# A selective-scan block between two quantised layers: a spread-out schedule, and POOL adding product pairs ahead of TensorE

**Profiler page.** One profiled execution on the slowest core, in us unless ns is written; L12 is line 12 of the kernel. 1 busy time (PEld: TensorE's weight loads), 2 busy tenths in 40 slices (PEclk: granted clock), 3 DMA queues, 4 the chain that ended last, 5 costly groups with the idle time before them and its releaser, 6 DMA issues. The chain is left out here.

```text
span 4776.7 us, 37547 instructions
## 1 busy us (share of the span) xinstructions
PE 3991.7 (84%) x9232; PEld 1700.7 (36%) x9232; DVE 4298.0 (90%) x3568; ACT 2855.6 (60%) x5589; POOL 3521.1 (74%) x3194
## 2 busy tenths in 40 slices
PE   4678797978989798897978989797897978879676
PEld 1233343433334243343434334343343433334232
DVE  3499999899999999989999998989999999999995
ACT  1466666656665666666656666666666666666552
POOL 2286968778686786968778686886868778696784
PEclk8889898989999899998989999898998989999898
DMA  2302012120121212012121211212012120211200
GB/s 57 111 24 98 25 42 91 38 100 27 59 72 42 95 31 100 27 40 91 40 98 31 79 48 47 91 36 98 29 36 96 40 93 31 92 39 40 78 18 13
DMA packets 123337, 279.79 MB, mean 59 GB/s; under 512 B 20576, under 2 KB 20576, under 8 KB 123120
## 3 DMA queue, kind: packets, MB, share of 16 engines
q1 hardware_dynamic: 123120, 277.41, 17.6%
HBM read 242.72 MB, written 34.64 MB: 58 GB/s over the span
## 5 line engine op out<-in xcount | busy, mean ns | idle before, releaser
L491 POOL TENSOR_TENSOR bx<-u,b_all 128x1024 f32<-128x1024 f32 x1024 | 2412.4, 2360 | 709.6 <-DVE hs L1059 684.1
L1059 DVE TENSOR_TENSOR_SCAN hs<-hs,bx 128x1024 f32<-128x1024 f32 x1024 | 2343.1, 2288 | 229.8 <-ACT hs L619 149.8
L784 PE MATMUL ys<-prod,ident 128*128 128x512 f32 x4096 | 2011.7, 632 | 535.7 <-DVE zs L1019 452.7
L784 PEld LDWEIGHTS ys<-prod,ident 128*128 128x128 f32 x4096 | 798.1, 201 | 1608.4 <-issue 951.7
L619 ACT ACTIVATE hs<-dt,neg_a 128x512 f32<-128x512 f32 x2048 | 1331.6, 682 | 33.1 <-ACT states L615 0.2
L1036 DVE TENSOR_TENSOR prod<-hs,c_all 128x1024 f32<-128x1024 f32 x1024 | 1246.5, 1217 | 15.2
L615 ACT ACTIVATE states<-hs 128x2 f32<-128x2 f32 x1022 | 173.8, 170 | 1116.7 <-DVE prod L1036 1113.1
L748 PE MATMUL post_bank<-w_out,zs 128*128 128x512 f32 x1024 | 461.9, 594 | 13.7 <-DVE post_x L921 11.3
L748 PE MATMUL xb<-xnT,w_in 128*128 128x512 f32 x1024 | 464.2, 596 | 5.4 <-ACT zs L682 4.1
L748 PE MATMUL pre_bank<-xnT,w_in 128*128 128x512 f32 x1024 | 460.9, 593 | 2.1 <-ACT zs L682 2.1
L748 PE MATMUL post_bank<-ffn_wT,post_qT 128*128 128x512 f32 x512 | 273.7, 685 | 106.5 <-ACT post_qT L575 106.5
(11 more groups left out here) (120 smaller groups left out, 3524.8 us busy)
## 6 DMA issues: line engine op xcount, KB each, us to landing
w_in<-in_L_attn_W_in SPq DMA_DIRECT2D x256, 256.0 KB, 2.6
b_all<-params_d SPq DMA_DIRECT2D x128, 512.0 KB, 5.3
c_all<-params_d SPq DMA_DIRECT2D x128, 512.0 KB, 5.2
pre_x<-in_L_attn_x SPq DMA_DIRECT2D x64, 256.0 KB, 2.8
skip_d<-pre_l SPq DMA_DIRECT2D x64, 256.0 KB, 2.0
post_x<-skip_d SPq DMA_DIRECT2D x64, 256.0 KB, 2.7
out_dram<-post_x SPq DMA_DIRECT2D x64, 256.0 KB, 2.2
dt_raw<-params_d SPq DMA_DIRECT2D x16, 256.0 KB, 3.4
```

The lines of the kernel that those rows point to most:

```text
L491: pool.tensor_tensor(bx[:, (m + 1) % 2, :, :], u[:, k % 2, :].rearrange("p (o t) -> p o t", o=1).to_broadcast((P, 2, BT)), b_all[:, 2 * q: ...
L784: ins = pe.matmul(ys[:, :], ident[:, :], prod[:, pair % PRODS, h, :], start=i + h == 0, stop=i + h == PAIRS)
L1059: dve.tensor_tensor_scan(hs[:, m % RING, :, :].rearrange("p h t -> p (h t)"), hs[:, m % RING, :, :].rearrange("p h t -> p (h t)"), bx[:, m ...
```

**Starting point.**

- median of 3 runs: 4778.19 us (4777.85 to 4785.04)
- the profiled execution's own time: 4778.5 us
- its span in the profile: 4776.7 us
- mean granted TensorE clock: 0.924 of full speed
- busy: VectorE (DVE): 4298.0 us, 90%
- busy: TensorE (PE): 3991.7 us, 84%
- busy: POOL: 3521.1 us, 74%
- busy: ScalarE (ACT): 2855.6 us, 60%

**Task.**

```python
def ffn(x):                                   # blocks of 32 values on the FP6 E2M3 grid
    xq, xs = mx_quantize(x); wq, ws = mx_quantize(weight)
    return (xq * xs) @ (wq * ws).T + bias

def mamba(x):                                 # D_INNER 1024, D_STATE 16, D_CONV 4
    x_proj, z = split(rmsnorm(x, norm_w) @ W_in)
    xc = silu(causal_depthwise_conv(x_proj, conv_w) + conv_b)
    dt_raw, B, C = split(xc @ W_x)            # 1, 16 and 16 columns
    dt = softplus(dt_raw * w_dt + b_dt)
    h[t] = exp(dt[t] * A) * h[t-1] + dt[t] * B[t] * xc[t]      # per channel and state
    y[t] = sum over the 16 states of h[t] * C[t]
    return ((y + xc * D) * silu(z)) @ W_out + x

x = x + 0.5 * ffn(layernorm(x))
x = x + mamba(layernorm(x))
x = x + 0.5 * ffn(layernorm(x))
```

**Change tried.**

- The slots of the stages move: the stage ahead of the scan starts 15 slots before its block instead of 11, the 16 fills lie in slots 24 to 51 instead of 28 to 50, and the four tiles behind the scan follow one another every 6 slots instead of 8, most steps of a tile closer together.
- In 18 of the 28 slots from 24 to 51 POOL adds the two units of a product pair in place, and TensorE then sums one matrix instead of two.
- Column 0 of B goes through DRAM: first_b is loaded from there one block ahead, instead of being copied by POOL when all of B has landed; in the first chunk of a block the state is carried into B pair by pair.
- ScalarE makes the first column's decay one slot earlier and resets the column in a step of its own.
- In the slot after that of the gate TensorE does its other work ahead of the sums.

```diff
--- before.py
+++ after.py
@@ -41,27 +41,28 @@
 
 
 
-AHEAD = -11
+AHEAD = -15
 X_LOAD, X_STATS, X_RSTD, X_QUANT, X_TRANS, X_EVAC, X_FFN, X_RES, X_RSTD2, X_NORM2, X_STORE, X_TRANS2, X_EVAC2 = (
     AHEAD + i for i in (0, 2, 3, 4, 8, 9, 10, 13, 14, 15, 16, 16, 17))
 PRE_STEP = 7
 
 
-IN_SLOT = [28, 31, 34, 37, 40, 43, 46, 49, 29, 32, 35, 38, 41, 44, 47, 50]
+IN_SLOT = [24, 28, 31, 35, 38, 42, 45, 49, 26, 30, 33, 37, 40, 44, 47, 51]
 IN_TURN = [sorted(IN_SLOT).index(m) for m in IN_SLOT]
-SILU_SLOT = [38, 38, 38, 47, 47, 47, 53, 53]
-Z_SILU_SLOT = [8, 8, 15, 15, 15, 21, 21, 21]
-PROJ_SLOT = [45, 46, 46, 48, 49, 50, 54, 54]
-W_SLOT = (0, 27)
+SILU_SLOT = [37, 37, 37, 47, 47, 47, 53, 53]
+Z_SILU_SLOT = [6, 6, 6, 12, 12, 12, 20, 20]
+PROJ_SLOT = [38, 39, 41, 48, 49, 50, 54, 54]
+W_SLOT = (0, 23)
 PARAM_SLOT, DT_SLOT = 56, 59
 
 
 Y_LOAD, Y_OUT, Y_RES, Y_RSTD, Y_QUANT, Y_TRANS, Y_EVAC, Y_FFN, Y_LAST, Y_STORE = (
-    5, 3, 7, 8, 12, 16, 17, 17, 19, 20)
-POST_STEP = 8
+    4, 3, 5, 6, 7, 12, 13, 13, 14, 15)
+POST_STEP = 6
 OUT_PARTS = 2
 DT_ADD_SLOT, U_SLOT = 61, 62
 SUMS = [(-2,), (-1,), (), (0, 1), (2,), (3,), (4,), (5,)]
+ADDED = [m for m in range(24, 52) if m % PAIRS in (0, 1, 2, 5, 7)]
 GATE = 2
 SHARED = 4
 
@@ -151,6 +152,7 @@
 
 
         params_d = nc.dram_tensor("params_d", [NP, BT], f32, kind="Internal").ap()
+        first_b_d = nc.dram_tensor("first_b_d", [NS, 1], f32, kind="Internal").ap()
         skip_d = nc.dram_tensor("skip_d", [SKIPS, TILES, P, DM], f32, kind="Internal").ap()
 
 
@@ -241,7 +243,8 @@
         first_decay_ready = sem("first_decay_ready")
         reset_set = sem("reset_set")
         state_decayed = sem("state_decayed")
-        first_b_kept = sem("first_b_kept")
+        first_b_stored = sem("first_b_stored")
+        first_b_loaded = sem("first_b_loaded")
         state_in_b = sem("state_in_b")
         first_b_scaled = sem("first_b_scaled")
         first_u_set = sem("first_u_set")
@@ -250,6 +253,7 @@
         scanned = sem("scanned")
         state_kept = sem("state_kept")
         prod_ready = sem("prod_ready")
+        pair_added = sem("pair_added")
         summed = sem("summed")
         gate_dve = sem("gate_dve")
 
@@ -353,10 +357,17 @@
                     for q in range(PAIRS):
                         wait(sp, c_loaded[q], nb * 16)
                         wait(sp, b_loaded[q], nb * 16)
+                    wait(sp, first_b_loaded, nb * 16)
+                    with nc.allow_non_contiguous_dma(reason="one column of sixteen rows"):
+                        sp.dma_start(first_b_d, params[1:1 + NS, 0:1]).then_inc(first_b_stored, 16)
                     sp.dma_start(params_d, params).then_inc(params_stored, 16)
                     wait(sp, params_stored, (nb + 1) * 16)
                     wait(sp, softplus, (nb * CH - 1) * SP_STEPS + 2)
                     sp.dma_start(dt_raw[:, :], params_d[0:1, :].to_broadcast((P, BT))).then_inc(dt_raw_loaded, 16)
+                    wait(sp, first_b_stored, (nb + 1) * 16)
+                    wait(sp, first_b_scaled, nb * CH)
+                    sp.dma_start(first_b[:, :], first_b_d.rearrange("n o -> o n").to_broadcast((P, NS)))\
+                        .then_inc(first_b_loaded, 16)
                 for q in range(PAIRS):
                     if m == PARAM_SLOT + max(q, 1):
                         wait(sp, bx_ready, nb * SLOTS - PAIRS + q + 1)
@@ -460,33 +471,40 @@
 
                 b, k = divmod(g, CH)
                 u0 = u[:, k % 2, 0:1]
-                if k == 0:
-                    for q in range(PAIRS):
-                        pool.wait_ge(b_loaded[q], (b + 1) * 16)
-                    wait(pool, state_in_b, g)
-                    pool.tensor_scalar(first_b[:, :], b_all[:, :, 0], 1.0, None, ALU.mult).then_inc(first_b_kept, 1)
                 pool.wait_ge(first_decay_ready, g + 1)
                 wait(pool, state_kept, (b - B_SZ) * SLOTS + (k + 1) * PAIRS)
-                wait(pool, state_in_b, g)
+                wait(pool, state_in_b, g + b * (PAIRS - 1) + (PAIRS - 1 if k else 0))
                 pool.tensor_tensor(kept_state[:, :], first_decay[:, :], states[:, b % B_SZ, k * NS:(k + 1) * NS],
                                    ALU.mult).then_inc(state_decayed, 1)
                 pool.wait_ge(u_ready, g + 1)
-                pool.wait_ge(first_b_kept, b + 1)
+                pool.wait_ge(first_b_loaded, (b + 1) * 16)
                 pool.tensor_scalar(scaled_b[:, :], first_b[:, :], u0, None, ALU.mult).then_inc(first_b_scaled, 1)
                 pool.wait_ge(first_b_scaled, g + 1)
                 pool.memset(u0, 1.0).then_inc(first_u_set, 1)
                 pool.wait_ge(state_decayed, g + 1)
-                wait(pool, bx_ready, g * PAIRS)
-                pool.tensor_tensor(b_all[:, :, 0], scaled_b[:, :], kept_state[:, :], ALU.add).then_inc(state_in_b, 1)
+                if k:
+                    wait(pool, bx_ready, g * PAIRS)
+                    pool.tensor_tensor(b_all[:, :, 0], scaled_b[:, :], kept_state[:, :], ALU.add)\
+                        .then_inc(state_in_b, 1)
+
+            def carry_into_pair(b, q):
+
+                pool.wait_ge(b_loaded[q], (b + 1) * 16)
+                pool.tensor_tensor(b_all[:, 2 * q:2 * q + 2, 0], scaled_b[:, 2 * q:2 * q + 2],
+                                   kept_state[:, 2 * q:2 * q + 2], ALU.add).then_inc(state_in_b, 1)
 
             def next_pair(b, m):
 
                 k, q = divmod((m + 1) % SLOTS, PAIRS)
                 n2 = b * SLOTS + m + 1
+                g = b * CH + (m + 1) // PAIRS
                 if q == 0:
-                    carry_in(b * CH + (m + 1) // PAIRS)
-                    pool.wait_ge(first_u_set, b * CH + (m + 1) // PAIRS + 1)
-                    pool.wait_ge(state_in_b, b * CH + (m + 1) // PAIRS + 1)
+                    carry_in(g)
+                    pool.wait_ge(first_u_set, g + 1)
+                if k == 0:
+                    carry_into_pair(g // CH, q)
+                if k == 0 or q == 0:
+                    pool.wait_ge(state_in_b, g + 1 + g // CH * (PAIRS - 1) + (PAIRS - 1 if k else q))
                 wait(pool, scanned, n2 - 1)
                 pool.tensor_tensor(bx[:, (m + 1) % 2, :, :],
                                    u[:, k % 2, :].rearrange("p (o t) -> p o t", o=1).to_broadcast((P, 2, BT)),
@@ -541,6 +559,10 @@
             def slot(b, par, m, scan, pre_on, ahead_on, post_on):
                 if scan and m < SLOTS - 1 or pre_on and m == SLOTS - 1:
                     next_pair(b, m)
+                if scan and m - 1 in ADDED:
+                    pool.wait_ge(prod_ready, b * SLOTS + m)
+                    pool.tensor_add(prod[:, (m - 1) % PRODS, 0, :], prod[:, (m - 1) % PRODS, 0, :],
+                                    prod[:, (m - 1) % PRODS, 1, :]).then_inc(pair_added, 1)
                 k, q = divmod(m, PAIRS)
                 if scan and q == 4 and k < CH - 1:
                     add_dt(b * CH + k + 1, (k + 1) % 2)
@@ -626,6 +648,10 @@
                 wait(act, state_decayed, g)
                 act.activation(first_decay[:, :], neg_a[:, k, :], ACT.Exp, scale=dt[:, k % 2, 0:1])\
                     .then_inc(first_decay_ready, 1)
+
+            def reset_column(g):
+
+                k = g % CH
                 act.wait_ge(first_decay_ready, g + 1)
                 act.wait_ge(u_ready, g + 1)
                 act.activation(dt[:, k % 2, 0:1], reset[:, :], ACT.Copy).then_inc(reset_set, 1)
@@ -640,6 +666,7 @@
                 j = tile_starting(m, X_EVAC, PRE_STEP)
                 if j is not None:
                     wait(act, params_stored, nb * 16)
+                    wait(act, first_b_stored, nb * 16)
                     evacuate(pre, nb * TILES + j)
                 j = tile_starting(m, X_NORM2, PRE_STEP)
                 if j is not None:
@@ -697,14 +724,18 @@
             def slot(b, par, m, scan, pre_on, ahead_on, post_on):
                 k, q = divmod(m, PAIRS)
                 if pre_on and m == SLOTS - 1:
-                    first_column((b + 1) * CH)
+                    reset_column((b + 1) * CH)
+                if scan and k < CH - 1 and q == PAIRS - 1:
+                    reset_column(b * CH + k + 1)
                 if scan and m < SLOTS - 1 or pre_on and m == SLOTS - 1:
                     next_decays(b, par, m, scan and (m > 0 or post_on))
                 if scan and k < CH - 1:
                     for step in {1: (1, 2), 2: (3,), 3: (4,)}.get(q, ()):
                         softplus_step(b, k + 1, step)
-                    if q == 6:
+                    if q == 5:
                         first_column(b * CH + k + 1)
+                if pre_on and m == SLOTS - 2:
+                    first_column((b + 1) * CH)
                 if scan and m in Z_SILU_SLOT:
                     for c in range(CH):
                         if m == Z_SILU_SLOT[c]:
@@ -779,10 +810,14 @@
                 k, i = divmod(pair % SLOTS, PAIRS)
                 if i == 0:
```

(22 more changed lines are left out.)

**Outcome.** Slower: a run takes 5.4% more time than it did.

| | before | after |
|---|---|---|
| median | 4778.02 us | 5038.16 us (5036.31 to 5041.28, 4 runs) |
| ratio | | 1.0544, 95% interval 1.0526 to 1.0562 |
| span of the profiled execution | 4776.7 us | 5039.4 us |
| VectorE busy in the span | 4298.0 us | 4313.8 us |
| VectorE idle in the span | 478.7 us | 725.6 us |

The kernel is 5.4% slower. VectorE, which bounds it, does nearly the same work; of the 263 us that the span grew, 247 us are idle time of VectorE (725.6 - 478.7).

What follows compares the result with a forecast made beforehand. VectorE was taken to bound the kernel. 115 us from the fills and 40 us from the state carried pair by pair, less 20 us of new waits, net 135 us, gave 4643 us, range 4570 to 4740.

Steps and rivals of the forecast that it cites:

- the new waits of the tighter tiles: Tiles after the scan get six slots instead of eight and follow their matmuls at once, costing 20 us.
- The fills give back 115 us: In the fills, fewer matrices on TensorE and 28 slots instead of 23 return 115 us of VectorE's idle time.
- The 70%: Share of VectorE's idle time in the fills, 10.7 us a block, expected back.
- The state carried in pair by pair gives back 40 us: At the scan's wait for POOL's bx, 79.1 us: not waiting for all of B returns half, 40 us.
- The way to the other side: POOL falls behind in added slots and tightened tiles; half of 366 us hits the scan, about 4846 us; slower 0.16.
- What bounds the kernel: In the scan stretch VectorE is the bound, busy 4218.6 of 4496 us; at most 277 us of waits can go.
- The direction: Whole kernel: faster 0.79, same 0.05, slower 0.16.

**Why the prediction was wrong.**

The main cause: in the tiles behind the scan the change sets VectorE's residual (the add after W_out) one slot behind the last W_out matmuls, where it stood three, and its last step one slot behind the tile's FFN, where it stood two. TensorE isn't done by then. VectorE waits in order, with the scan behind it: 256.0 us and 105.6 us in the scan stretch, where the kernel before had none of either. With those two steps moved in the kernel before (and the steps between them along), without any other part of the change, it took 5114.49 us against 4776.86 us; the change with one slot more at each step, and 7 slots a tile instead of 6, took 4704.05 us.

- **The step that failed: the new waits of the tighter tiles, taken as 20 us for the whole kernel.** They are 362 us. The number was not worked out from a row, though the trace of before had it: in one tile the last W_out matmul ended at 2249.39 us and the residual started at 2253.12 us. Two slots of 4.39 us earlier it would start at 2244.3 us, 5.0 us before that matmul's end. Measured: 256.0 / 59 = 4.3 us a tile. The last step differs by tile. In a block's first tile 5.9 us lay between FFN and last step, 1.5 us more than the slot that goes; in the second it was 1.7 us, 2.7 us too few. Measured were 105.6 / 60 = 1.8 us a tile. Done for all 60 tiles of the scan stretch of before, the account gives 352 us at the residual and 92 us at the last step. The kernel with those steps moved alone waited 330.5 and 141.0 us there, the whole change 256.0 and 105.6 us.
- **The fills give back 115 us: near in size, in part by luck.** The 70% behind it came from no row, and the fewer matrices and the wider spread were credited together. VectorE's wait for the decays fell by 136 us (149.8 to 13.8), but not by the fills alone: with only the slots of the tiles behind the scan moved it fell to 86.8 us. With these tiles spaced out, and so without the long waits there, it was 36.0 us, 114 us less than before. How much of that the adds bring isn't shown. In the change they are worth 17 us (5055.14 - 5038.16), and the wait is 10.9 us without them; in the old slots, where the fills stay crowded, they are worth 87 us.
- **The state carried in pair by pair gives back 40 us: the wait fell so, the time is not shown to.** The scan's wait for bx fell from 79.1 to 39.7 us. That alone proves little: with the two steps of the tiles moved alone, and the state carried in as before, it fell to 46.4 us. The code changes alone, with the old slots and without adds, brought it to 6.2 us, and yet took 26 us more than before: they also make TensorE sum later after the gate, and products then waited 106.4 us for a buffer. The prediction gave that reordering no price; in the change VectorE's products waited 59.2 us, for which the profile names no releaser. In all 16 blocks this is the product of slot 4, and it starts 0.1 us after the sum that frees its buffer. No run undid the reordering alone.
- **The way to the other side named POOL, and POOL was not it.** It does work 364 us more (3521.1 to 3884.8). Yet without the adds the change took 5055.14 us, and with the adds in the old slots the kernel took 4716.32 us, 1.2% faster than before. VectorE's two large instructions did not slow either: the scan took 2287 ns (median) in both kernels, the product 1217 ns in the mean. The Trainium skill says in "GPSIMD Engine Reference", section 8 (Key points), that GpSimd shares its SBUF interfaces with VectorE and contends, among others, with VectorE instructions that read two operands from SBUF. The scan and the product each read one of theirs, hs, from PSUM, so the trace doesn't speak against it. An add that reads two (dt, once a block) did go from 672 to 845 ns (median), but to 844 ns without POOL's adds too: 3 us in all, and no run shows why.
- **What bounds the kernel was right**: VectorE's busy time in the scan stretch is 4219 us before and 4220 us after. The direction was decided by its waits, and the prediction summed those that the change takes away and guessed those that it makes.

What stays open: no run closed the two distances one at a time. Nor did one keep the old distances at 6 slots a tile. The kernel leaves no room for that: W_out (two slots), the residual, the transposes of the tile before it, that tile's FFN and last step take turns in the one bank post_bank; with two slots for W_out and one for each of the others, that is all six. So the spacing of 6 forces the short distances, and with 8 slots the short distances cost by themselves.

**What to carry to other kernels.**

When a change moves steps of one engine closer to the engine that feeds them, work out each distance from the trace: end of the producer, start of the consumer, minus the slots that are taken away. If it comes out negative, every occurrence is a wait of the bounding engine, and on an in-order queue all that follows waits too. A busy share doesn't show it: what had protected this kernel were some 3 us between two rows (the mean over its tiles), with no wait in any list. Work it out for every tile: one tile had 5.9 us at a step where the next had 1.7 us.

Size such terms before those of the intended gain. And test each part of a change of many parts by itself: here the slots of the tiles behind the scan, put alone into the kernel before, made it 4% slower, and they hid that the same change with these tiles spaced out is 1.5% faster than before.

**What the runs showed of the hardware.**

TensorE's clock made a late matmul later still. Below is a window over the FFN of a block's first tile behind the scan in the kernel after, and then one over that of before (PEclk, the granted clock as a share of full speed, is the third figure from the end):

```profile
2359.50:2365.50 6.00, 6.00 (x8) 2.61 (x9) 3.00 (x3) 3.08 (x6) 5.56 (x10) 0.53 0.12 44
```

```profile
2263.30:2266.70 3.40, 3.40 (x8) 1.54 (x9) 3.40 (x3) 2.02 (x4) 2.99 (x6) 1.00 0.00 0
```

After, TensorE had sat idle 3.36 us ahead of it, until ScalarE had copied the transposed tile; the granted clock of the FFN was 0.53, nearly all at the lower level, 1.2 of 2.4 GHz. Its eight records took 6.50 us; before, after 1.42 us idle, the clock was 1.00 and they took 3.70 us. The 2.8 us are most of the 3.48 us that VectorE then waited for it. The Trainium skill describes such a gate in "TensorE: Matmul & The Clock Gate" (What's actually happening): idleness throttles the engine to 1.2 GHz and activity releases it; the trace agrees. It is not the main cause, though. The kernel before has such FFNs too: that of the next tile, after 4.99 us idle, took 5.40 us. Over the 60 tiles an FFN took 4.3 us in the mean before and 4.8 us after (3.70 us in the median of both), 0.5 us a tile, which makes some 28 of the 362 us. The FFN ahead of the scan, which stands in front of W_out in TensorE's queue, slowed more (841 ns a record in the mean, 619 ns before); but with 7 slots a tile it ran nearly as slowly (818 ns), and that kernel was faster than before.
